# A three-phase audio tower: mixture and projection moved half a step on, the gate's second half among the delta rule, packs loaded in two parts, two gathers a step at the end

### What is the reference?

```python
h = tok(x)                                       # segment attention
# gated delta rule, 4 heads of 64
q, k, v = (silu(causal_dwconv(y @ W, c)) for ...)   # y = layernorm(h)
beta = sigmoid(y @ Wb)
d = delta_rule_chunkwise(q, k, v, beta)          # a scan over chunks with a state S
s, l = causal_dwconv(v, fir_short), causal_dwconv(v, fir_long)
g = concat([y, stats(s), stats(l), stats(d), stats(v)], -1)
w = softmax((gelu(g @ w1 + b1) @ w2 + b2) / temp)  # the gate, 4 weights a head
o = w[0] * s + w[1] * l + w[2] * d + w[3] * v      # the mixture
h = h + rmsnorm(o) @ Wo                          # the projection
# experts: two of six for each token
y = layernorm(h)
logits = anchors_match(tanh(y @ proj_w / 0.3))
weights = softmax over the two best logits
h = h + sum_e weights[e] * (gelu(y @ w1[e]) @ w2[e])
```

### What was edited?

Only the third phase and its plan change. The groups are (2, 2, 4, ...) in place of (4, 4, ...), which makes 258 tiles of 252. The mixture (weigh, mix_add, mean_squares, normed_mixture) of a block moves from the end of its gate's step to the start of the next; its projection, second norm and routing follow later in that step, in the banks of the experts' slots (7 and 3) in place of 4, 5, 2 and 6. The second half of the gate runs between the parts of the delta rule, and the experts' slots that stood there run among the products and the merges. The output matmul of a slot is called one slot later, with two buffers for the GELU's result. A pack is loaded in two transfers (q/k part, v part). After step 31, steps are 8, 8, 16, 16, ... slots wide in place of 8, and up to two blocks are gathered in one step, into two buffers.

```diff
-GROUPS = (4,) * 6 + (3, 2, 2, 1)
+GROUPS = (2, 2) + (4,) * 5 + (3, 2, 2, 1)
...
         for b in range(NB):
             out = self.slot_of[self.pairs_before[self.group[b] + 1] - 1]
-            s = next(s for s in range(3 * NB) if self.base(s + 1) > out)
-            i = max(i, s if s < NB and out <= self.base(s) + 1 else s + 1)
+            s = self.step_of(out + 1)
+            first = s if s < NB and out <= self.base(s) else s + 1
+            if many < (1 if i < NB else 2) and i >= first:
+                many += 1
+            else:
+                i, many = max(i + 1, first), 1
             self.gather_step.append(i)
-            i += 1
...
     def width(self, i):
-        return 4 if i < self.NB else 8
+        return 4 if i < self.NB else 8 if i < self.NB + 2 else 16
...
-        def load_a(sp, n, s):
-            sp.dma_start(pa[s][:, :], dram["packa"][n]).then_inc(pa_loaded[s].sem, 16)
+        def load_qk(sp, n, s):
+            sp.dma_start(pa[s][:, 0:VTOK], dram["packa"][n][:, 0:VTOK]).then_inc(pq_loaded[s].sem, 16)
+
+        def load_v(sp, n, s):
+            sp.dma_start(pa[s][:, VTOK:], dram["packa"][n][:, VTOK:]).then_inc(pv_loaded[s].sem, 16)
...
             def _(pe):
                 def step(i):
...
+                    if 0 <= n < NB:
+                        products(n, n % 2, 1)
+                    hidden(k)
+                    expert_out(k - 1, e - 1, e - 1)
+                    transpose_tokens(k + 1, e - 1, e - 1)
...
+                    expert_out(k + 1, e - 1, e - 1)
+                    hidden(k + 2)
                     if 0 <= e < NB:
                         transpose_mixture(e, e % 2)
-                    expert_out(k)
...
+                    if 0 <= n < NB:
+                        updates(n, n % 2, 0)
+                    if 0 <= e < NB:
+                        transpose_y(e)
+                    hidden(k + 3)
+                    if 0 <= n < NB:
+                        state_update(n, n % 2, 0)
+                        outputs(n, 0)
+                        kb_state(n, n % 2, 1)
+                        q_state(n, n % 2, 1)
+                        updates(n, n % 2, 1)
+                    if 0 <= e < NB:
+                        route(e)
                     if 0 <= it < NB:
                         gate_x(it, it % 2, 2)
+                    if 0 <= n < NB:
+                        state_update(n, n % 2, 1)
+                    if 0 <= e < NB:
+                        match_anchors(e)
+                    if 0 <= n < NB:
+                        outputs(n, 1)
+                        kb_state(n, n % 2, 2)
+                    if 0 <= it < NB:
                         gate_x(it, it % 2, 3)
+                    if 0 <= n < NB:
+                        q_state(n, n % 2, 2)
+                        updates(n, n % 2, 2)
+                    if 0 <= it < NB:
                         gate_s(it, 1)
                     if 0 <= n < NB:
-                        merge_c(n)
+                        outputs(n, 2)
                     if 0 <= it < NB:
                         gate_out(it)
                     if 0 <= e < NB:
-                        transpose_y(e)
+                        ranks(e)
+                    transpose_tokens(k + 4, e, e)
                     if 0 <= it < NB:
                         fold_gate(it)
...
                     for q in range(4, plan.width(i)):
-                        hidden(k + q, e)
-                        expert_out(k + q)
-                        transpose_tokens(k + q + 1)
+                        hidden(k + q)
+                        expert_out(k + q - 1, e, e)
+                        transpose_tokens(k + q + 1, e, e)
...
             def _(act):
                 def step(i):
...
+                    if 0 <= n < NB:
+                        copy_update(n, 1)
+                    if 0 <= e < NB:
+                        squash(e)
+                    if 0 <= n < NB:
+                        copy_update(n, 2)
                     if 0 <= it < NB:
                         gelu_gate(it, 2)
                         gelu_gate(it, 3)
...
             def _(dve):
                 def step(i):
...
+                    if 0 <= e < NB:
+                        weigh(e, e % 2, 2)
+                        dve.wait_ge(*fsw_ready.now(e))
+                        mix_add(e, e % 2, 1, ta[:, :].rearrange("p (m d) -> p m d", d=DH))
...
+                    for c in plan.gathers[i - 1] if i else ():
+                        for j in range(2 * BLK):
+                            combine(c, j)
...
+                    if 0 <= it < NB:
+                        gate_logits(it)
+                    if 0 <= e < NB:
+                        routing_weights(e)
+                    if 0 <= it < NB:
+                        gate_weights(it)
...
             def _(pool):
                 def gather(c):
...
-                    if c:
-                        pool.wait_ge(*combined.now(c - 1))
+                    s, earlier = plan.buf[c], plan.before_in_buffer(c)
+                    if earlier is not None:
+                        pool.wait_ge(*combined.now(earlier))
...
```

More of the change, by code:

```diff
@@ L106, in __init__, with step_of, before_in_buffer @@
         self.pair_at = {k: p for p, k in enumerate(self.slot_of)}
-        self.gather_step, i = [], 0
+        self.gather_step, i, many = [], 0, 0
         for b in range(NB):
             out = self.slot_of[self.pairs_before[self.group[b] + 1] - 1]
-            s = next(s for s in range(3 * NB) if self.base(s + 1) > out)
-            i = max(i, s if s < NB and out <= self.base(s) + 1 else s + 1)
-            self.gather_step.append(i)
-            i += 1
-        self.gathered_in = {s: b for b, s in enumerate(self.gather_step)}
-        self.steps = i + 1
+            s = self.step_of(out + 1)
[4 more added lines that the diff above has]
+                i, many = max(i + 1, first), 1
+            self.gather_step.append(i)
+        self.gathers = [[b for b in range(NB) if self.gather_step[b] == s] for s in range(i + 2)]
+        self.steps = i + 2
+        alone = sum(s < NB for s in self.gather_step)
+        self.buf = [0 if b < alone else (b - alone + 1) % 2 for b in range(NB)]
+        self.nth = [self.buf[:b].count(self.buf[b]) for b in range(NB)]
     def width(self, i):
-        return 4 if i < self.NB else 8
+        return 4 if i < self.NB else 8 if i < self.NB + 2 else 16
     def base(self, i):
-        return 4 * min(i, self.NB) + 8 * max(i - self.NB, 0)
+        return sum(self.width(s) for s in range(i))
+    def step_of(self, slot):
+        return next(s for s in range(3 * self.NB) if self.base(s + 1) > slot)
+    def before_in_buffer(self, b):
+        return max((a for a in range(b) if self.buf[a] == self.buf[b]), default=None)
     def newest(self, slot):
@@ L1323, in third_phase @@
         late = Region(X[2][:, :, :, :].rearrange("p s j i -> p (s j i)"))
-        G = late.take(2 * BLK, D).rearrange("p (k b) n -> p k b n", k=2)
+        G = [late.take(2 * BLK, D).rearrange("p (k b) n -> p k b n", k=2)]
         op = [late.take(2, D) for s in range(2)]
+        he = [late.take(2, P) for s in range(2)]
+        last = Region(X[1][:, :, :, :].rearrange("p s j i -> p (s j i)"))
+        G.append(last.take(2 * BLK, D).rearrange("p (k b) n -> p k b n", k=2))
+        hc = [hc, last.take(BLK, D)]
         solve_step, solve_loaded, solve_stored, late_stored, fl_stored = (
@@ L1351, in third_phase @@
         mlp_bank = [bank[n] for n in (4, 5, 4, 5)]
-        pa_loaded = [signal(f"pa_loaded{s}", 16) for s in range(2)]
+        pq_loaded = [signal(f"pq_loaded{s}", 16) for s in range(2)]
+        pv_loaded = [signal(f"pv_loaded{s}", 16) for s in range(2)]
         pb_loaded = [signal(f"pb_loaded{s}", 16) for s in range(2)]
@@ L1357, in third_phase @@
         h2_stored = [signal(f"h2_stored{s}", 16) for s in range(2)]
-        hc_loaded = signal("hc_loaded", 16)
-        out_rows = signal("out_rows", 16)
+        hc_loaded = [signal(f"hc_loaded{s}", 16) for s in range(2)]
+        out_rows = [signal(f"out_rows{s}", 16) for s in range(2)]
         uf_loaded = [signal(f"uf_loaded{s}", 16 * NQ) for s in range(2)]
@@ L1404, in third_phase @@
         scattered = Signal(c.enter_context(nc.semaphore("scattered")), 16 * 2 * BLK, primed=0)
-        gathered = Signal(c.enter_context(nc.semaphore("gathered")), 16 * 2 * BLK, primed=0)
+        gathered = [Signal(c.enter_context(nc.semaphore(f"gathered{s}")), 16 * 2 * BLK, primed=0) for s in range(2)]
         combined = signal("combined", 2 * BLK)
@@ L1454, in load_packs @@
             sp.wait_ge(fl_stored[1], 16 * FQ)
-            load_a(sp, 0, 0)
+            load_qk(sp, 0, 0)
+            load_v(sp, 0, 0)
             load_b(sp, 0, 0)
@@ L1614, in step @@
                     load_tokens(k + 6)
[L1615 to L1619, removed]
+                    for c in plan.gathers[i]:
+                        load_residual(c)
+                    for part in (2 * i, 2 * i + 1):
```

(56 more changed lines are left out.)

357 lines of the change are left out of this document (144 added, 213 removed).

### What did one profiled run look like?

How to read it: one execution, slowest core, us unless ns; L and a number is a source line. 1 busy time by engine, 2 the same in 40 slices (tenths; PEclk the granted TensorE clock), 3 DMA queues, 4 the chain that set the end, 5 groups by cost and what they waited for, 6 DMA issues and landing times.

```text
span 2758.6 us, 60227 instructions
## 1 busy us (share of the span) xinstructions
PE 2286.9 (83%) x21042; PEld 1753.1 (64%) x21042; DVE 1792.3 (65%) x5204; ACT 1348.4 (49%) x2785; POOL 976.9 (35%) x798
## 2 busy tenths in 40 slices
PE   6999999998948889989899898899888888876540
PEld 4666666666836667766676676676766666655430
DVE  5999999996973566766666666566566666542002
ACT  4888888885522343445445454345345445432210
POOL 1444444443000232323344444443433433433014
PEclk9999999999965686889989899889889899986765
DMA  2777677677981435476686775665665665556553
GB/s 91 254 243 246 234 234 241 229 245 284 376 313 67 160 140 184 161 270 231 227 280 235 273 238 174 225 232 175 223 201 186 213 206 194 186 161 190 160 157 122
DMA packets 361962, 583.47 MB, mean 212 GB/s; under 512 B 133470, under 2 KB 274878, under 8 KB 352190
## 3 DMA queue, kind: packets, MB, share of 16 engines
q1 hardware_dynamic: 338766, 505.67, 54.7%
q0 software_dynamic: 20592, 61.37, 6.2%
q10 hardware_dynamic: 2304, 12.58, 1.1%
HBM read 369.39 MB, written 277.48 MB: 234 GB/s over the span
## 4 chain that ended last, share of the span: by engine, by line
PE 48%; DVE 9%; issue 5%; SPq 4%; ACT 2%; DMA 1%; POOL 1%; another core or an unknown queue 0%; POOLq 0%; DVEq 0%
PE bank L1764 7%; PE bank L1651 4%; PE bank L1870 4%; PE bank L1881 4%; PE bank L1741 3%; PE bank L1725 3%; PE bank L1802 3%; PE bank L1856 2%; SPq L1538 2%; PE bank L1771 2%; PE bank L1684 2%; PE bank L1692 2%; PE bank L1734 2%; DVE v_all L2240 2%; PE bank L1701 1%
## 5 line engine op out<-in xcount | busy, mean ns | idle before, releaser
L799 DVE SCALAR_TENSOR_TENSOR Y<-bank,convw,Y 128x383 f32<-128x383 f32 (+2 forms) x576 | 330.4, 602 | 3.8 <-ACT Y L687 3.5
L505 PE MATMUL bank<-pb,wqkv 128*128 128x384 f32 x768 | 283.1, 493 | 1.8 <-DVE Y L799 1.8
L2568 POOL DMA_INDIRECT rows<-v_all,posi x144 | 157.2, 1091 | 314.6 <-DMA rows<-v_all,posi 245.2
L1870 PE MATMUL bank<-ypT,wp 128*128 128x128 f32 x1008 | 174.9, 328 | 85.1 <-DMA wp<-wpack 60.2
L1870 PEld LDWEIGHTS bank<-ypT,wp 128*128 128x128 f32 x1008 | 151.1, 230 | 111.3 <-DMA wp<-wpack 69.3
L2582 POOL DMA_INDIRECT X<-rows,posi x144 | 152.9, 1062 | 194.3 <-DVE v_all L2397 155.3
L2397 DVE SCALAR_TENSOR_TENSOR v_all<-X,wk,v_all 128x256 f32<-128x256 f32 x192 | 103.6, 597 | 179.8 <-DMA v_all<-h2s 120.3
L1764 PE MATMUL bank<-v_all,w1g 128*128 128x384 f32 x512 | 195.0, 516 | 3.8 <-DVE v_all L2264 2.2
L1881 PE MATMUL bank<-wp,he 128*128 128x256 f32 x504 | 180.0, 492 | 13.3 <-ACT he L2004 11.9
L1971 ACT ACTIVATE W<-bank 128x256 f32<-128x256 f32 x96 | 36.8, 383 | 283.3 <-PE bank L1725 281.5
L505 PEld LDWEIGHTS bank<-pb,wqkv 128*128 128x128 f32 x768 | 132.6, 192 | 61.3 <-DVE Y L799 8.2
(11 more groups left out here) (259 smaller groups left out, 5853.2 us busy)
## 6 DMA issues: line engine op xcount, KB each, us to landing
wp<-wpack SPq DMA_DIRECT2D x252, 256.0 KB
packa<-pa SPq DMA_DIRECT2D x32, 1932.0 KB, 6.2
v_all<-packa SPq DMA_DIRECT2D x32, 1932.0 KB
rows<-toeplitz SPq DMA_DIRECT2D x16, 2496.0 KB, 12.8
packb<-pb SPq DMA_DIRECT2D x32, 768.0 KB, 6.0
v_all<-packb SPq DMA_DIRECT2D x32, 768.0 KB, 11.3
yp<-rows SPq DMA_DIRECT2D x192, 128.0 KB
rows<-X SPq DMA_DIRECT2D x192, 128.0 KB
```

What stands on the lines that cost most here:

```text
L505: mm = pe.matmul(proj_bank[j][:, 0:T], wqkv[:, a, j * P:(j + 1) * P], xnT[:, a, :], start=(a == 0), stop=(a == HALF - 1), skip_group_check ...
L799: dve.scalar_tensor_tensor(out=Y[:, j, lag:T], in0=proj_bank[j][:, 0:T - lag], scalar=convw[:, j, CK - 1 - lag:CK - lag], in1=Y[:, j, lag: ...
L1870: mm = pe.matmul(bank[6][:, t * P:(t + 1) * P], wp[p % RING][:, t, a * DE:(a + 1) * DE], ypT[:, t, a, :], start=(a == 0), stop=(a == HALF ...
L2568: pool.indirect_dma_start(region[g % SETS], bass.IndirectOffsetOnAxis(ap=posi[:, f, j:j + 1], axis=0), y[f % 2][:, b * D:(b + 1) * D], Non ...
```

### How fast was the old version?

| | |
|---|---|
| time before, median of 3 | 2771.02 us (2770.5 to 2775.47) |
| profiled execution | 2760.34 us, span 2758.6 us |
| PE, PEld busy | 2286.9 us (83%), 1753.1 us (64%) |
| DVE, ACT, POOL busy | 1792.3 us (65%), 1348.4 us (49%), 976.9 us (35%) |
| mean granted TensorE clock | 0.865 |

### Did it help?

Run time went up by 1.7%.

| | before | after |
|---|---|---|
| median, both kernels on the same chip | 2768.22 us | 2818.57 us |
| ratio to before, 95% interval (from the single runs, not the two medians) | 1 | 1.0173 (1.0146 to 1.0200) |
| span of the profiled execution | 2758.6 us | 2798.0 us |
| last output of the delta rule starts at | 2420.9 us | 2470.6 us |
| last output matmul of the experts starts at | 2670.3 us | 2745.4 us |

The change made the kernel slower by 1.7%, some 48 us. In the two profiles the 32 steps end 49.7 us later, the experts that are left take 274.8 us in place of 249.4, and the drain behind them is 35.7 us shorter: 49.7 + 25.4 - 35.7 = 39.4 us, the difference of the spans.

The account below looks back on a forecast made before the run. The prediction took PE, busy 178.87 of 200 us, to bound the kernel in the 32 steps. Its terms summed as 2771 - 60 + 13 - 37 = 2687 us, with a range of 2620 to 2755.

Parts of the forecast that it names:

- The change takes away about half of the idle time, 60 us: In the 32 steps: about half of PE's idle time goes, 2 us a step, 60 us in all.
- the two waits that the change was to relieve: PE's waits for the routing chain before the ranks, 42.2 us, and the delta rule's output before q_state, 38.3 us.
- The strongest way to a slower end is ScalarE's changing of functions between the updates, 2843 us: Delta rule: smaller gate fill and ScalarE's function changes cost 3 us a step, giving 2843 us; chance of slower 0.12.
- The three added pairs cost 13 us: Smaller first groups add three pairs of 16 matmuls, 4.4 us of PE each, about 13 us more.
- The stretch of the experts behind step 31 stays as it is: After step 31 some 33 pairs go at 7.1 us each; the second GELU buffer does not shorten that.
- Two gathers a step save 37 us at the end: At the end, from 2676 us: paired blocks and overlapped gathers take 45 us in place of 82, 37 us less.

### Why was the prediction wrong?

The forecast was 2687 us, within 2620 to 2755: 60 us less in the 32 steps, 13 more for three added pairs of expert tiles, 37 less at the end. Measured were 2818.57 us, 1.7% more than before.

**The main cause.** The change put the mixture, wide operations of 0.94 to 2.06 us each, at the head of VectorE's queue in every step, and called three short transpositions (0.57 us each) behind it that the matmul engine needs for the first merge of the triangular factors. The first merge waited for them 31 times, 76.7 us in all; before the change that wait was not there. With the three calls moved ahead of the mixture and nothing else changed, the kernel took 1.0043 times the time before (1.0012 to 1.0075) in place of 1.0173: some 36 of the 48 us (25 to 47 by the intervals) were this one place in a queue.

**"The change takes away about half of the idle time, 60 us."** This is the step that failed: the profiles have the end of the 32 steps 50 us later, not 60 earlier. The prediction counted the two waits that the change was to relieve, and they were relieved: the wait before the ranks (the places of the routed rows), 40 us over the steps, went, and that before q_state (the delta rule's product of query and state) fell from 77 to 47 us. But it did not walk through the other engines' queues at the new place of the moved work. There the first merge (77 us) and the chunk products (62 us in place of 7) got new waits, and the idle time of the matmul engine in the steps went up from 174 to 259 us. Both come from order, not from load: with 2.2 us of the mixture's work left out of each step, on top of the transpositions moved ahead, the ratio was 1.0031 in place of 1.0043, while with ScalarE's copies of the products moved ahead of unrelated copies and of the mixture's squares the products' waits fell from 54 to 20 us. The Trainium skill, "TensorE: Matmul & The Clock Gate", section "Architectural detail: the array is 16× 32×32, not 1× 128×128", says that ScalarE and VectorE take their queues strictly in order. The trace agrees: in the step shown, VectorE stood 1.40 us for the squares of the mixture, and the transpositions, which do not use them, came behind.

**"The strongest way to a slower end is ScalarE's changing of functions between the updates, 2843 us."** The direction of this rival came true, but not its mechanism. The prediction feared 3 us a step, 96 us in all, between the parts of the delta rule. The delta rule's outputs did wait 28 us for ScalarE's copy, new, but the delta rule with the ranks as a whole waits less than before, by the sums of its lines some 83 us in place of 141; the loss lies ahead of it, in the products and the first merge.

**"The three added pairs cost 13 us."** With the groups as before, and three pairs fewer, the ratio was 1.0203 (1.0142 to 1.0264), not below 1.0173, so no price shows. That their work falls into time that the engine waits anyway would explain it and was not shown by itself.

**"The stretch of the experts behind step 31 stays as it is."** It grew from 249.4 to 274.8 us. Putting the output matmul back into its slot there left 273.9 us, so that alone is not why. What the prediction left out is that work moved half a step on is also half a step that the last block still has to do when the steps are over: its row positions come 26.5 us later, counted from the last output of the delta rule, and the experts' rest behind them is as long as before (159.3 us in place of 160.4). This fits the 25.4 us and was not separated by a run.

**"Two gathers a step save 37 us at the end."** Right: 88.3 us became 52.6 us behind the last expert matmul, 35.7 us less. The overlap that it counted on is there in part: the last four blocks' combining still waited 25 us for gathers, which GpSimd issues one behind the other.

**What was not in the prediction at all.** The change also doubled the fills of the row regions (DRAM to DRAM copies of 2.5 MB each) to two a step, which its description does not name. Those of step 4 were under way when the first expert weights were called for, SyncE issued these weights some 10 us late, and the matmul engine waited 15.0 us. With no fills in steps 4 and 5 that wait was gone and the step took 45 us in place of 62, though only some 6 us of it were left in step 31 and the ratio, 1.0141 (1.0091 to 1.0190), is not clear of 1.0173.

**What is left open.** Between blocks 7 and 17 the changed kernel falls behind by 32 us, behind block 17 by 6 more only, though the merge waits in all of them; moving the transpositions lowers the first figure to 18 us. The clock has a part in both: it hides waits in the second stretch and adds to them in the first (below). Why the loss nearly stops at block 17 was not tried, nor were the packs in two loads or the gate's second half among the delta rule by themselves; among the matmul engine's waits in the steps after the change there is none for a pack.

### What carries over to other kernels?

When work is moved to relieve one wait, list for every engine what now stands behind it in that engine's queue and who needs that; a short operation that another engine needs goes ahead of a long one that nobody needs yet. A relieved wait is not yet a gain: here some 70 us of waits went, and the order at the new place cost more than that. Work moved on by half a step in a software pipeline can come back at the end, when there are no steps left to hide it, and transfers made twice as dense are paid for where the next urgent load stands behind them.

### What did the runs show of the hardware?

Idle time of the matmul engine did not translate into time one to one, because its granted clock moved with it. The windows from block 17's transposition of the statistics to block 31's, before and then after:

```profile
1701.00:2432.00 731.00, 644.82 (x5695) 502.82 (x5692) 448.85 (x1455) 335.75 (x685) 302.75 (x237) 0.88 0.60 198
```

```profile
1760.00:2496.00 736.00, 620.15 (x5547) 486.45 (x5545) 462.09 (x1447) 332.04 (x680) 299.53 (x237) 0.91 0.61 194
```

The engine is idle for 116 us in place of 86, but the stretch is only 5 us longer: it ran more of its matmuls at 2.4 GHz and fewer at 1.2 GHz (mean granted 0.91 in place of 0.88). Some 4 us of the fall in busy time are the one block's merges that fall outside this window after the change. From block 7 to block 17 it went the other way, again before and then after:

```profile
1202.82:1701.16 498.34, 445.11 (x4085) 347.32 (x4084) 324.27 (x1032) 240.58 (x494) 199.01 (x152) 0.92 0.71 243
```

```profile
1228.72:1759.54 530.82, 453.13 (x4007) 351.95 (x4005) 337.47 (x1033) 234.24 (x479) 198.65 (x152) 0.88 0.56 180
```

There the engine was idle for 78 us in place of 53 and, with fewer matmuls, busy for 8 us more at the lower clock. With the output matmul back in its slot behind step 31 it was idle for 90 us in place of 119, the mean clock was 0.60 in place of 0.70, and the stretch was as long as before.

In the kernel before, the clock fell to 1.2 GHz behind the thin stretch of the delta rule's end, where the wait before the ranks also lay, and came back in the products that follow: from 1836 to 1838 us the engine was busy for 0.27 us, from 1838 to 1846 us the granted clock was 0.50, and from 1848 us it was 1.00. The Trainium skill, "TensorE: Matmul & The Clock Gate", section "What's actually happening", says that the throttled state is the default and activity releases it. The trace agrees: behind the 2 us with 0.27 us of work the granted clock was 0.50, and it rose to 1.00 while the engine was at work. That more idle time in sum would mean a lower clock is so from block 7 to 17 and not so behind block 17, where the mean rose with it. So the sum of the idle time alone does not tell what the clock will be.
